# The last turn of an attention and FFN kernel takes the queries in two halves

## The diff under test

In the last turn a unit is no longer one group of four heads for 512 queries. It is two groups for 256 queries, so the first eight units finish the first half of the queries and the last eight the second half. The products with K and V are issued as two sets of 256 columns; the exponential keeps its shape. The last turn gets tables of its own for the places and banks of its pieces: the b_ pieces of sequence 6 are placed in units 2 to 14, and new pieces, z_, carry the first half of sequence 7: Wo in unit 13, the transposes and the first gate in unit 15, and the rest in gaps of the tail (16 to 19). The tail itself does the second half alone. There are fewer dummy products. VectorE's order for the last turn and the tail is written out. New SBUF buffers (zx2, zx2T_parts, zth, zga, zhT) hold the first half's values. The half_ functions do on 256 columns what their full namesakes do on 512.

The diff, cut to its core:

```diff
-WARM_LAST = {"on": 8, "x2n": 11, "x2T": 3}
+WARM_LAST = {"on": 4, "x2n": 4, "x2T": 2}
...
+LAST_SIDE = {2: (["b_Wo"], []),
+        5: ([], ["b_x2T"]),
+        6: ([], ["b_g0"]),
+        7: ([], ["b_u0", "b_g1"]),
+        8: (["b_u1/01"], ["b_u1/2"]),
+        9: (["b_g2/01"], ["b_g2/2", "b_u2/0"]),
+        10: (["b_u2/12"], []),
+        11: (["b_d/012"], []),
+        12: (["b_d/34"], ["b_d/56"]),
+        13: (["b_d/78", "z_Wo"], []),
+        14: (["b_d/9A"], ["b_d/B"]),
+        15: (["z_x2T"], ["z_g0"]),
+        16: (["z_u0", "z_g1"], []),
+        17: (["z_u1", "z_g2", "z_u2/01"], []),
+        18: (["z_u2/2"], []),
+        19: (["z_d"], [])}
...
+LAST_BANK = {"b_Wo": 1, "b_x2T": 0, "b_g0": 1, "b_u0": 0, "b_g1": 1, "b_u1": 0, "b_g2": 1, "b_u2": 0, "b_d": 1,
+             "z_Wo": 0, "z_x2T": 0, "z_g0": 1, "z_u0": 0, "z_g1": 1, "z_u1": 0, "z_g2": 1, "z_u2": 0, "z_d": 1}
...
-PHASES = {"first": "fae", "loop": "abe", "near": "ab", "last": "b"}
-TURNS_AHEAD = {"e": 2, "f": 1, "a": 1, "b": -1}
+def bank_index(phase, piece):
+
+    return (LAST_BANK if phase == "last" else BANK)[piece]
+
+
+PHASES = {"first": "fae", "loop": "abe", "near": "ab", "last": "bz"}
+TURNS_AHEAD = {"e": 2, "f": 1, "a": 1, "b": -1, "z": 0}
...
+            LAST_TANH_AT = {6: 0, 7: 1, 9: 2}
+            HALF_TANH_AT = {15: 0}
...
+            def copy_last_x2T():
+                act.wait_ge(x2T_filled, B + 1)
+                act.activation(x2T[:, 0:S // 2], last_x2T[:, 0:S // 2], ACT.Copy, scale=X2_UNIT).then_inc(last_x2T_done, 1)
+
+            half_tanh(0, 1)
+            half_tanh(0, 2)
+            copy_last_x2T()
+            half_tanh(1, 0)
+            half_tanh(1, 1)
+            half_tanh(1, 2)
...
+            def half_scores_of(u):
+
+                qh, o, kt = u // (NU // 2), u // NT % NO, u % NT
+                pe.wait_ge(exp_done, 2 * NU * (B - 1) + 2 * u - 1)
+                for k, g in enumerate((2 * o, 2 * o + 1)):
+                    cols = slice(k * S // 2, (k + 1) * S // 2)
+                    for j in range(NG):
+                        r = slice(STRIP * j, STRIP * (j + 1))
+                        last = pe.matmul(scores[:, j if j < TRIPLE else TRIPLE + u % 2, cols],
+                                         kst[r, g, kt * P:(kt + 1) * P], qst[r, g, half_cols[qh]], start=True, stop=True)
+                        if k == 1 and j >= TRIPLE - 1:
+                            last.then_inc(qk_done, 1)
+
+            def half_times_v(u):
+
+                qh, o, kt = u // (NU // 2), u // NT % NO, u % NT
+                pe.wait_ge(exp_done, 2 * NU * (B - 1) + 2 * u + 2)
+                if u in (0, NT):
+                    pe.wait_ge(vaugA_done if u == 0 else vaugB_done, B)
+                if kt == 0:
+                    pe.wait_ge(sums_taken, NO * (B - 1) + u // NT)
+                for k, g in enumerate((2 * o, 2 * o + 1)):
+                    cols = slice(k * S // 2, (k + 1) * S // 2)
+                    for j in range(NG):
+                        last = pe.matmul(oacc[STRIP * j:STRIP * (j + 1), half_cols[qh]], vaug[:, kt, NG * g + j, :],
+                                         probs[:, kt, j, cols], start=(kt == 0 and k == 0), stop=(kt == NT - 1 and k == 1))
                 last.then_inc(pv_done, 1)
 
...
-                    if u == NU // 2:
+                    if u == (NT if phase == "last" else NU // 2):
...
-            times_v(B, -1)
-
+            half_times_v(NU - 1)
+
+            def of_first_half(gap):
+                for part in LAST_SIDE.get(NU + gap, ([], []))[0]:
+                    piece(part, B - 1, occupants_before("last", B - 1, whole(part)) if steps_of(part)[0] == 0 else [],
+                          "last")
+
+            of_first_half(0)
             keep_warm(WARM_LAST["on"], scores[:, 1, 0:P])
-            pe.wait_ge(y_done, B - 1)
-            for half, tiles in enumerate(half_tiles):
-                pe.wait_ge(onT_done, B + half)
-                for k, t in enumerate(tiles):
-                    last = pe.matmul(Wos[half][:, k * D:(k + 1) * D], onT[:, t * P:(t + 1) * P], wo[:, :],
-                                     start=True, stop=True)
-                last.then_inc(Wo_filled, 1)
-            keep_warm(WARM_LAST["x2n"], scores[:, 1, 0:P])
-
-            for half, tiles in enumerate(half_tiles):
-                pe.wait_ge(x2n_done, NT * (B - 1) + tiles[-1] + 1)
-                transposes(x2Ts[half], lambda t: x2n[:, t, :], tiles).then_inc(x2T_filled, 1)
-                if half == 0:
-                    keep_warm(WARM_LAST["x2T"], scores[:, 1, 0:P])
-
-            def last_product(bank, weights, half):
-                cols = half_cols[half]
-                return pe.matmul(bank[:, cols], weights, x2T[:, cols], start=True, stop=True)
+            tiles = half_tiles[1]
+            pe.wait_ge(onT_done, B + 1)
+            for k, t in enumerate(tiles):
+                last = pe.matmul(last_Wo[:, k * D:(k + 1) * D], onT[:, t * P:(t + 1) * P], wo[:, :],
+                                 start=True, stop=True)
+            last.then_inc(Wo_filled, 1)
+            of_first_half(1)
+            keep_warm(WARM_LAST["x2n"], scores[:, 2, 0:P])
+            pe.wait_ge(x2n_done, NT * B)
+            transposes(last_x2T, lambda t: x2n[:, t, :], tiles).then_inc(x2T_filled, 1)
+            of_first_half(2)
+            keep_warm(WARM_LAST["x2T"], scores[:, 2, 0:P])
+            pe.wait_ge(last_x2T_done, 1)
+
+            def last_product(bank, weights):
+                return pe.matmul(bank[:, 0:S // 2], weights, x2T[:, 0:S // 2], start=True, stop=True)
 
             for j in range(NF):
-                for half in range(2):
-                    if j == 0:
-                        pe.wait_ge(last_x2T_done, half + 1)
-                    if j == 0 and half == 0:
-                        pe.wait_ge(x2_done, B + 1)
-                    last = last_product(last_gates[j], wgT[:, j, :], half)
-                last.then_inc(g_filled, 1)
-                for half in range(2):
-                    last = last_product(last_ups[j], wuT[:, j, :], half)
-                last.then_inc(u_filled, 1)
+                last_product(last_gates[j], wgT[:, j, :]).then_inc(g_filled, 1)
+                if j == 1:
+                    pe.wait_ge(x2_done, B + 1)
+                last_product(last_ups[j], wuT[:, j, :]).then_inc(u_filled, 1)
+            of_first_half(3)
 
             for j in range(NF):
-                pe.wait_ge(h_done, NF * (B - 1) + j + 1)
-                for t in range(NT):
-                    down = pe.matmul(last_downs[t], hT[:, j, t * P:(t + 1) * P], wdT[:, j, :],
+                pe.wait_ge(h_done, NF * B + j + 1)
+                if j == 0:
+                    pe.wait_ge(ga_done, NF * B + 2)
+                for k in range(HALF_TILES):
+                    down = pe.matmul(last_downs[k], hT[:, j, k * P:(k + 1) * P], wdT[:, j, :],
                                      start=(j == 0), stop=(j == NF - 1))
                     if j == NF - 1:
...
+            take_sums(B - 2, 1)
+            divide(B - 2, 1)
+            turn_heads(B - 2)
+            fill_v(B - 1, 1)
+            ln2_stats(B - 2, "last")
+            take_sums(B - 1, 0, 0)
+            ln2_apply(B - 2)
+            copy_x2T(B - 2, "last")
+            divide(B - 1, 0, 0)
+            silu(B - 2, 0, gate_bank(0))
+            times_up(B - 2, 0, up_bank(0))
+            silu(B - 2, 1, gate_bank(1))
+            take_sums(B - 1, 1, 0)
+            divide(B - 1, 1, 0)
+            times_up(B - 2, 1, up_bank(1))
+            turn_heads(B - 1, 0)
+            silu(B - 2, 2, gate_bank(2))
+            times_up(B - 2, 2, up_bank(2))
+            take_sums(B - 1, 0, 1)
+            divide(B - 1, 0, 1)
+            half_ln2_stats(0)
+            half_ln2_apply(0)
+            result(B - 2, "last")
+            half_copy_x2T()
+            half_silu(0, 0)
+            take_sums(B - 1, 1, 1)
+            divide(B - 1, 1, 1)
+            turn_heads(B - 1, 1)
+            half_times_up(0, 0)
+            half_silu(0, 1)
+            half_ln2_stats(1)
+            half_times_up(0, 1)
+            half_ln2_apply(1)
+            half_silu(0, 2)
+            half_times_up(0, 2)
+            half_silu(1, 0)
+            half_times_up(1, 0)
+            half_silu(1, 1)
+            half_times_up(1, 1)
+            half_silu(1, 2)
+            half_times_up(1, 2)
+            half_result()
+
+            for k in range(HALF_TILES):
+                dve.wait_ge(d_filled, B + k + 1)
+                last = dve.tensor_tensor(out=y[:, HALF_TILES + k, :], in0=last_downs[k], in1=x2[:, HALF_TILES + k, :],
+                                         op=ALU.add)
+            last.then_inc(y_done, 1)
```

More of the change, by code:

```diff
@@ L119, in steps_in @@
 def steps_in(name):
-    return {"g": 3, "u": 3, "d": NT * NF, "r": 1, "x": 1}.get(name[2], NT)
+    full = {"g": 3, "u": 3, "d": NT * NF, "r": 1, "x": 1}.get(name[2], NT)
```

(157 more changed lines are left out.)

## The program it belongs to

```python
x = x + attn(layernorm(x))     # x: 8 x 512 x 128, 16 heads of size 8
x = x + ffn(layernorm(x))

# attn: q, k, v = x @ W + b, each head layer-normed with scale and bias;
#       softmax(q k^T / sqrt(8)) v, all heads joined, @ Wo + bo
# ffn:  h = silu(x @ w_gate) * (x @ w_up);  h @ w_down    (int weights / 127)
```

## Where the time went without the edit

| quantity | value |
|---|---|
| time, median of 3 runs | 319.85 us (319.84 to 320.78) |
| profiled execution, its time | 320.89 us |
| profiled execution, its span | 319.1 us |
| TensorE (PE) busy | 292.8 us, 92% |
| ScalarE (ACT) busy | 269.0 us, 84% |
| VectorE (DVE) busy | 237.4 us, 74% |
| GpSimd (POOL) busy | 50.6 us, 16% |
| granted TensorE clock, mean | 0.995 |

### One profiled run, no edit

The page is one execution under the profiler, slowest core; times in us unless marked ns, Lnnn a source line. Parts: engine busy times, 40 slices in busy tenths (PEclk is TensorE's granted clock), DMA queues, the critical chain, the costliest instruction groups (busy, mean ns, idle before and its releaser), DMA issues. The chain is left out here.

```text
span 319.1 us, 10318 instructions
## 1 busy us (share of the span) xinstructions
PE 292.8 (92%) x4002; PEld 130.2 (41%) x4002; DVE 237.4 (74%) x631; ACT 269.0 (84%) x300; POOL 50.6 (16%) x93
## 2 busy tenths in 40 slices
PE   7877968899999999999999999999998998899996
PEld 7863311243343434443343325432442332233676
DVE  4998999169967897869966996699676764354355
ACT  4528877999989999899989998999999998999511
POOL 7610110041004200140005100410031100300020
PEclk9999998999999999999999999999999999999999
DMA  7434150213305240406022411322031403000000
GB/s 211 132 99 144 64 168 1 70 69 101 101 4 168 66 136 3 153 20 185 4 99 66 136 61 34 98 99 99 2 102 66 134 2 135 2 0 2 35 3 33
DMA packets 21716, 24.76 MB, mean 78 GB/s; under 512 B 2096, under 2 KB 17712, under 8 KB 21680
## 3 DMA queue, kind: packets, MB, share of 16 engines
q1 hardware_dynamic: 21104, 23.59, 22.7%
q10 hardware_dynamic: 576, 0.69, 0.6%
HBM read 15.36 MB, written 8.65 MB: 75 GB/s over the span
## 5 line engine op out<-in xcount | busy, mean ns | idle before, releaser
L805 ACT ACTIVATE probs<-scores 128x1536 f32<-128x1536 f32 (+1 forms) x256 | 248.7, 1026 | 22.3 <-PE scores L940 19.1
L955 PE MATMUL oacc<-probs,vaug 128*32 128x512 f32 x1024 | 135.6, 602 | 4.2 <-DVE sums_t L1302 1.9
L940 PE MATMUL scores<-qst,kst 32*128 32x512 f16 x512 | 50.7, 386 | 11.7 <-ACT probs L805 9.5
L940 PEld LDWEIGHTS scores<-qst,kst 32*128 32x128 f16 x512 | 13.0, 91 | 93.8 <-ACT probs L805 86.6
L623 POOL TENSOR_SCALAR ve<-mv 128x4 f32<-128x4 f32 (+1 forms) x17 | 4.3, 252 | 216.8 <-DVE v_c L1136 132.4
L878 PE MATMUL side<-x2T_parts,gu_parts 128*32 128x512 f16 x504 | 36.0, 381 | 0.0
L955 PEld LDWEIGHTS oacc<-probs,vaug 128*32 128x32 f32 x1024 | 26.6, 109 | 22.1 <-ACT probs L805 15.2
L878 PE MATMUL side<-wqkv,xT 128*32 128x128 f32 x736 | 29.9, 278 | 1.4 <-issue 0.9
L878 PEld LDWEIGHTS side<-wqkv,xT 128*32 128x32 f32 x736 | 18.3, 109 | 13.7 <-issue 12.6
L878 PE MATMUL side<-wdT,hT 128*32 128x128 f32 x672 | 23.8, 275 | 0.0
L878 PEld LDWEIGHTS side<-wdT,hT 128*32 128x32 f32 x672 | 18.1, 110 | 11.6 <-issue 9.5
(11 more groups left out here) (161 smaller groups left out, 296.2 us busy)
## 6 DMA issues: line engine op xcount, KB each, us to landing
parts_dram<-parts SPq DMA_DIRECT2D x16, 256.0 KB, 2.5
qst<-parts_dram SPq DMA_DIRECT2D x15, 256.0 KB, 2.7
kst<-parts_dram SPq DMA_DIRECT2D x15, 256.0 KB, 3.0
x_res<-in_x SPq DMA_DIRECT2D x8, 256.0 KB, 3.4
parts_dram<-parts SPq DMA_DIRECT2D x16, 128.0 KB, 1.9
x_in<-in_x SPq DMA_DIRECT2D x7, 256.0 KB, 3.0
xT<-in_xT SPq DMA_DIRECT2D x7, 256.0 KB, 2.6
out_dram<-y SPq DMA_DIRECT2D x7, 256.0 KB, 2.1
```

What stands on the lines that cost most here:

```text
L805: act.activation(out, src, ACT.Exp).then_inc(exp_done, 1)
L940: last = pe.matmul(scores[:, j if j < TRIPLE else TRIPLE + u % 2, :], kst[r, g, kt * P:(kt + 1) * P], qst[r, g, :], start=True, stop=True)
L955: last = pe.matmul(oacc[STRIP * j:STRIP * (j + 1), :], vaug[:, kt, NG * g + j, :], probs[:, kt, j, :], start=first, stop=last_of_half)
```

## Forecast, written ahead of the run

Bound: the last turn by a loop of scores and exponential, about 2.0 us a unit, then an 18.4 us serial tail. Sum: 319.85 - 3.6 (tail) + 1.8 (turn) = 318.05 us; expected 318.0, range 316.2 to 320.0.

## Measured

Change in run time: -0.77%.

The kernel takes 317.58 us (median of 4 runs, 317.29 to 317.96) against 319.85 us before (median of 4 runs). The ratio is 0.9923, with a 95% interval of 0.9904 to 0.9942: 2.27 us, or 0.8%, faster.

A forecast was written before the change was run, and what follows sets the result against it.

The forecast's parts named there:

- The main cause of the gain: Tail, gate and up products: with half the columns they need about 2.7 us instead of 5.65, 3.0 us less.
- An earlier start: Tail, first gate product: starts some 0.8 us sooner than 7.6 us after the last P·V.
- The end of the tail: Last down products and sums halved, about 1.2 us less; first half's down products ahead of them, about 1.4 us more.
- the term that was mis-sized: Last turn: added and squeezed pieces charged 1.0 us, split score and P·V products 0.8 us; 1.8 us longer.
- The step that failed: Last turn, split products: more instructions before the exponential may start cost 0.05 us in each of 16 units, 0.8 us.
- The other side: Last turn: 0.25 us per unit plus 0.8 us norm wait in unit 15, turn 5.8 us longer, 322.0 us; slower 0.14.

## Review

### Why the prediction was right in size, and which term was off

The forecast was 318.0 us, from a tail 3.6 us shorter and a last turn 1.8 us longer. Measured: 317.58 us, with a tail 3.45 us shorter and a last turn 0.92 us longer.

**The main cause of the gain.** In the tail the gate and up products run over 256 tokens instead of 512, and TensorE is what ends last there: the stretch from the first gate to the last up fell from 5.65 to 2.75 us, 2.90 us less. Issuing each of these products twice, so that as many columns are streamed as before, lengthened the tail by 2.60 us and brought the time back to that of the kernel before (320.20 us beside 320.19). The forecast had 2.7 us for the stretch. It needed VectorE's half as well: its silu and product take 0.84 us for one gate and up, beside 0.87 on TensorE, and took 1.38 at full width; that part is read from the traces and was not run alone.

**An earlier start.** The step was that the second half's sums would no longer stand behind the first half's on VectorE, and the first gate would start 0.8 us sooner. It starts 0.84 us sooner, 6.75 us after the last P·V instead of 7.59, but the number is right partly by luck. Before, VectorE issued the first half's add with the residual only when the second half's sums had gone through it, 2.92 us after the last P·V, and the second half's add at 4.08; the one add that is left now comes at 2.42. So the transposes of the last norm start 1.70 us sooner (5.61 us after the last P·V instead of 7.31), more than twice what was forecast. The forecast left out what gives half of it back: before, the first gate was that of the first half, whose copy by ScalarE was long done, and it began 0.28 us after the start of those transposes; now it waits for the only copy, which ends 0.86 us after that start, and stands behind two dummy products, and begins 1.14 us after it. This is read from the two traces; no run changes VectorE's order alone.

**The end of the tail.** The last down products and sums were to be 1.2 us shorter, and the first half's down products, queued ahead of them, to take back 1.4. Together the end grew by 0.29 us, where 0.2 was forecast: the first half's down products take 1.45 us of it, and the rest is 1.16 us shorter. With the first half's down products left out the tail was 1.24 us shorter: the halving of the tail is partly paid back in the tail itself.

**The last turn: the term that was mis-sized.** The older sequence's pieces, squeezed into fewer units, and the first half's pieces were charged 1.0 us together. The turn grew by 0.92: with the new places of the older pieces alone, put into the kernel before, it was 0.62 us longer, and the unit that has the first half's Wo took 2.20 us against 2.01 there without it. The step that failed is the other one, that the longer run of split instructions before the exponential may start would cost 0.05 us in each of 16 units, 0.8 us; no row gave that price. It costs at most 0.09 us in all: eight score products of 256 columns take 0.40 us, as four of 512 do, and sixteen records of P·V 1.07 us against 1.06 for eight. Units without pieces take 2.00 to 2.01 us, as before, but for one, unit 3, with 2.10.

The Trainium skill, in TensorEngine Tiling (Array Packing), section Instruction Overhead, sets the overhead of a matmul at about 60 cycles and says that one with a single column takes as long as one with 60. By that, halves of 256 columns are still long enough; the trace agrees, with 1.07 us for the halves and 1.06 us for the whole, and no run here goes down to 60 columns.

**The other side.** The strongest way to a slower kernel was a loop longer by 0.25 us a unit and a 0.8 us wait for the first half's norm in the last unit, unit 15. The loop did not grow, and TensorE waited 0.16 us for that norm. The first half's transposes and gate in unit 15 were free: the exponentials of that turn end at 299.79 us and the last P·V begins at 299.84, so the gate ran inside a wait that was there anyway, and from the unit's first score to the end of the last P·V it is 3.56 us, before 3.60.

**The sum.** The two stretches give -3.45 + 0.92 = -2.53 us, the medians -2.27, and the interval of the ratio reaches from -1.9 to -3.1 us. So the tail was forecast to 0.15 us, and nearly all of the miss is the turn. The fewer dummy products alone give none of the gain: put into the kernel before they left its tail at 18.42 us, against 18.44. Whether the shorter tail needs them, to leave TensorE free when the norm is ready, was not run.

One point stays open. Of the 0.30 us of the turn that the new places of the older pieces do not explain, 0.19 us stand in the unit with the first half's Wo and 0.09 us in unit 3, which has no piece at all. There the chain of waits has 0.14 us of issue ahead of the next scores, time in which TensorE waits for nothing that the profile shows, where it has 0.05 with full-width products. All three traces with split products show it. The likely cause is the wait for the second part of the queries and keys: the change moves it from unit 8 to unit 4, right ahead of these scores. One turn earlier, where both kernels have it ahead of unit 8, both have 0.12 us of issue there (the kernel before at 247.73) and 0.05 ahead of the three units in front of it. No run takes this wait out.

### What to carry to other kernels

When the last item of a pipeline leaves a serial tail, splitting it so that its first part finishes early is worth what the engine that ends last in the tail no longer has to do, here 2.9 us of gate and up products, and not the whole of the work moved. Look also at what the two halves hid for each other: with one half left, the copy ahead of the first gate stands open. Pay for it in waits that exist: a piece in a unit where TensorE waits for the exponential is free, one that makes the unit longer than the exponential costs its surplus, and work put ahead of the very last products costs nearly all of its time. To judge such a change, cut the span at marks that both programs share; the spans of two single executions differed by 0.6 us in a part that was the same.

### What was not expected of the hardware

Twice as many score and P·V instructions over the same columns cost next to no time: units without pieces take 2.00 to 2.01 us, as before, but for one with 2.10. The last turn of the kernel after has 638 matmul records against 409, most of the difference from the split, and its weight loads, 15.78 us busy against 10.36, run beside the matmuls. The kernel before with 24 fewer dummy records in its tail (80 against 104 matmul records) kept the granted clock at 1.00 there, the 2.4 GHz level, with TensorE busy for 12.78 of 18.42 us. In the tail without the first half's down products the mean granted clock was 0.98, but all of the loss lay in its last 2.7 us, from the end of the last down products on: 0.88 there, with TensorE busy for 0.20 us, and 1.00 until then.
